# A gated cross-attention and expert kernel: another order of the first loads, and identity transposes in the prologue and the first steps

**Profile.** One profiled execution on the slowest core, in us unless ns is written; L12 is line 12 of the kernel. 1 busy time (PEld: TensorE's weight loads), 2 busy tenths in 40 slices (PEclk: granted clock), 3 DMA queues, 4 the chain that ended last, 5 costly groups with the idle time before them and its releaser, 6 DMA issues.

```text
span 273.6 us, 7115 instructions; the slowest of 8 cores (270.1 to 273.6 us)
## 1 busy us (share of the span) xinstructions
PE 242.7 (89%) x2790; PEld 190.3 (70%) x2790; DVE 217.2 (79%) x397; ACT 189.8 (69%) x341; POOL 159.5 (58%) x173
## 2 busy tenths in 40 slices
PE   6496799999999799999698999998979796999994
PEld 6473477788687486766476777586747486999983
DVE  4767978667979879887986977878889995469994
ACT  1537668867867668877677788757685788437683
POOL 4522860428897899788776299429599020024543
PEclk9869669999999889999999899898999999999999
DMA  6999897997999974999999998999999899200000
GB/s 162 290 331 196 171 225 147 234 154 133 168 172 237 186 161 97 139 211 216 181 161 272 180 239 171 182 200 136 290 128 284 116 191 143 31 4 2 4 2 15
DMA packets 138778, 44.90 MB, mean 164 GB/s; under 512 B 123910, under 2 KB 137722, under 8 KB 138618
## 3 DMA queue, kind: packets, MB, share of 16 engines
q1 hardware_dynamic: 124586, 36.16, 73.7%
q10 hardware_dynamic: 14160, 8.30, 12.9%
HBM read 13.56 MB, written 0.10 MB: 50 GB/s over the span
## 4 chain that ended last, share of the span: by engine, by line
PE 51%; DVE 17%; DMA 12%; ACT 8%; issue 6%; SPq 3%; POOL 0%; POOLq 0%; ACTq 0%; DVEq 0%
PE banks L701 7%; DMA wraw<-Plo 6%; PE banks L703 6%; PE banks L722 6%; PE banks L702 6%; PE banks L723 6%; PE banks L724 6%; DVE Plo L1158 5%; DVE negm L1175 5%; PE banks L667 4%; DMA pt_first<-Plo 3%; PE banks L619 3%; DMA first_raw<-in_ctx_main 3%; SPq L439 2%; DVE first_raw L1213 2%
## 5 line engine op out<-in xcount | busy, mean ns | idle before, releaser
L1175 DVE TENSOR_REDUCE negm<-banks 128x1 f32<-128x1444 f32 (+3 forms) x40 | 67.8, 1695 | 27.3 <-PE banks L703 27.2
L1158 DVE SCALAR_TENSOR_TENSOR Plo<-prob,rinv,Phi 128x1444 f16<-128x1444 f32 (+3 forms) x40 | 77.4, 1934 | 0.7 <-DMA wraw<-Plo 0.6
L939 ACT ACTIVATE prob<-banks,negm 128x1444 f32<-128x1444 f32 (+3 forms) x40 | 59.7, 1493 | 22.8 <-DVE negm L1175 21.2
L910 ACT ACTIVATE Phi<-prob,rinv 128x1444 f16<-128x1444 f32 (+3 forms) x40 | 61.1, 1527 | 14.4 <-DVE rinv L1167 14.1
L722 PE MATMUL banks<-pt_first,Xhi 128*128 128x128 f16 (+2 forms) x307 | 51.7, 219 | 5.2 <-DMA pt_first<-Plo 3.9
L701 PE MATMUL banks<-XThi,QThi 128*128 128x512 f16 (+4 forms) x134 | 49.3, 368 | 4.0 <-ACT prob L939 4.0
L723 PE MATMUL banks<-pt_first,Xhi 128*128 128x128 f16 (+2 forms) x307 | 51.6, 219 | 0.0
L724 PE MATMUL banks<-pt_first,Xlo 128*128 128x128 f16 (+2 forms) x307 | 51.5, 218 | 0.0
L703 PE MATMUL banks<-XThi,QTlo 128*128 128x512 f16 (+4 forms) x134 | 49.1, 367 | 0.0
L702 PE MATMUL banks<-XTlo,QThi 128*128 128x512 f16 (+4 forms) x134 | 49.1, 366 | 0.0
L722 PEld LDWEIGHTS banks<-pt_first,Xhi 128*128 128x128 f16 x307 | 30.1, 100 | 8.0 <-issue 5.3
(11 more groups left out here) (170 smaller groups left out, 597.4 us busy)
## 6 DMA issues: line engine op xcount, KB each, us to landing
wraw<-in_experts ACTq DMA_DIRECT2D x24, 256.0 KB, 4.8
wraw<-in_folds SPq DMA_DIRECT2D x1, 2048.0 KB, 16.3
space<-in_ctx_T ACTq DMA_DIRECT2D x2, 722.0 KB, 5.7
wraw<-in_folds SPq DMA_DIRECT2D x2, 512.0 KB, 8.5
rest_params<-in_rest_params SPq DMA_DIRECT2D x1, 708.0 KB, 18.1
space<-in_ctx_main SPq DMA_DIRECT2D x1, 704.0 KB
first_raw<-in_ctx_main ACTq DMA_DIRECT2D x2, 256.0 KB, 5.5
pt_first<-Phi SPq DMA_TRANSPOSE x27, 4.6
```

What stands on the lines that cost most here:

```text
L910: fn(Phi[:r, h, 0:keys], prob[:r, h, 0:keys], ACT.Copy, scale=rinv[:r, h:h + 1]).then_inc(S["hi_ready"], 1)
L939: fn(out, scores_of(g), ACT.Exp, bias=negm[:r, h:h + 1], accum_out=lsum[:r, h:h + 1]).then_inc(S["exp_done"], job.parts)
L1158: v.scalar_tensor_tensor(out=Plo[:r, h, cols], in0=prob[:r, h, cols], scalar=rinv[:r, h:h + 1], in1=Phi[:r, h, cols], op0=ALU.mult, op1=AL ...
L1175: v.reduce_max(negm[:r, h:h + 1], scores_of(g), AX.XY if job.lat else AX.X, negate=True).then_inc(S["negm_ready"], 1)
```

**Starting point.**

- median of 3 runs: 275.81 us (275.54 to 276.72)
- profiled execution: 275.77 us
- its span, slowest core (core 4): 273.6 us
- spans of the 8 cores: 270.1 to 273.6 us
- mean granted TensorE clock per core: 0.932 to 0.971
- busy share of TensorE, VectorE, ScalarE, GpSimd: 89%, 79%, 69%, 58%
- chain that ended last, by engine: TensorE 51%, VectorE 17%, DMA 12%, ScalarE 8%, issue 6%

**Reference program.**

```python
x = x + tanh(g_xattn[0]) * _L0_xattn_ref(ctx_1024, _layernorm(x), ...)   # 8 heads, keys: context and latents
x = x + tanh(g_ffn[0])   * _L0_ffn_ref(_layernorm(x), ...)               # three 128x128 products, tanh
x = x + tanh(g_xattn[1]) * _L1_xattn_ref(_layernorm(x), ctx_1024, ...)   # 16 heads
x = x + tanh(g_ffn[1])   * _L1_ffn_ref(_layernorm(x), ...)               # 8 experts, top 2
...
xn = layernorm(x, ln_m_w, ln_m_b)          # here x is the context, (16, 1444, 128)
ln = layernorm(latents, ln_l_w, ln_l_b)    # latents: the normalised x, (16, 100, 128)
q = ln @ Wq
kv = concatenate([xn, ln], axis=-2) @ Wkv
sim = einsum('bhid,bhjd->bhij', q, k);  attn = softmax(sim);  out = einsum('bhij,bhjd->bhid', attn, v)
```

**Modification.** The first loads are issued in another order and from other queues. Before, SyncE issued x, folds 0 to 7, context chunk 2, its tail; ScalarE issued chunks 0 and 1. Now SyncE issues x, chunk 1, folds 0 to 7; ScalarE issues chunk 0, chunk 2, and the tail after the padding is set. TensorE transposes the identity 30 instead of 26 times at the start, 16 more times between the pieces of the prologue, and 8 times between the two score parts of steps 1 and 2. The default bank of these transposes is bank 2 instead of bank 7 (`side`); in the steps it is `zbank`, which is first used in step 3.

```diff
@@ block.sync
             sp.dma_start(x[:NQ, :, :], a["x"]).then_inc(S["x_in"], 16)
+            rows = slice(*CHUNKS[1])
+            sp.dma_start(raw[0][:, rows, :], a["ctx_main"][0, :, rows, :]).then_inc(S["ctx_1"], 16)
             sp.dma_start(wraw[:, 0:8, :], a["folds"][:, 0:8, :]).then_inc(S["first_fold_in"], 16)
-            first, past = CHUNKS[2][0], KT - 1
-            sp.dma_start(raw[0][:, first:past, :], a["ctx_main"][0, :, first:past, :]).then_inc(S["ctx_2"], 16)
             sp.wait_ge(S["pad_ready"], 1)
-            sp.dma_start(raw[0][:KLAST, KT - 1, :], a["ctx_tail"][0]).then_inc(S["ctx_2"], 16)
@@ block.tensor
-            def keep_clock(n):
+            def keep_clock(n, bank=banks[:, 2, :]):
 
                 for _ in range(n):
-                    tr(side[:, 0:P], ident[:, :], ident[:, :])
+                    tr(bank[:, 0:P], ident[:, :], ident[:, :])
...
                     if e[1]:
-                        keep_clock(8)
+                        keep_clock(8, side)
...
                 for n, part in enumerate(parts_of(g)):
+                    if 1 <= g <= 2 and n == 1:
+                        keep_clock(8, zbank)
...
-            keep_clock(26)
+            keep_clock(30)
...
+            keep_clock(2)
             piece(PROLOGUE[0])
+            keep_clock(3)
             first_context(0)
+            keep_clock(5)
             pe.wait_ge(S["fold_done"], FIRST_FOLDS)
             piece(PROLOGUE[1])
             first_context(1)
+            keep_clock(4)
             first_context(2)
             piece(PROLOGUE[2])
+            keep_clock(2)
             for g in range(NT):
@@ block.scalar
-            for n in range(2):
-                rows = slice(*CHUNKS[n])
-                act.dma_start(raw[0][:, rows, :], a["ctx_main"][0, :, rows, :]).then_inc(S[f"ctx_{n}"], 16)
+            rows, past = slice(*CHUNKS[0]), KT - 1
+            act.dma_start(raw[0][:, rows, :], a["ctx_main"][0, :, rows, :]).then_inc(S["ctx_0"], 16)
+            first = CHUNKS[2][0]
+            act.dma_start(raw[0][:, first:past, :], a["ctx_main"][0, :, first:past, :]).then_inc(S["ctx_2"], 16)
+            act.wait_ge(S["pad_ready"], 1)
+            act.dma_start(raw[0][:KLAST, past, :], a["ctx_tail"][0]).then_inc(S["ctx_2"], 16)
             act.dma_start(norm_params[:, :], a["norm_params"][:, 4 * C:4 * C + NORM_COLS]).then_inc(S["norm_params_in"], 16)
```

**Outcome.** The edit saved 0.52% of the run time.

The changed kernel takes 274.35 us (median of 21 runs, 272.74 to 295.48) beside 275.87 us before (median of 21, 274.34 to 291.65). The ratio is 0.9948, with a 95% interval of 0.9927 to 0.997: faster by half a per cent, 1.5 us by the medians, where 4.5 us were forecast.

The account below looks back on a forecast made before the run. The change acts in the first 40 us; from about 50 us TensorE is nearly always busy. Gains of 1 + 2.3 + 2 less 0.5 make 4.8 us; shaded for uneven cores, 271.3 us from 275.8, range 268.3 to 274.6.

Parts of the forecast that it names:

- the loads: Start of the kernel: chunk 1 ahead of the folds runs statistics some 1.5 us earlier, folds 0.5 to 1 us later; 1 us net.
- the clock in the prologue: From 13 to 19.9 us, nearly all TensorE: identity transposes hold the clock, granted at 0.50 before; gain about 2.3 us.
- the clock in steps 1 to 3: Clock at 0.50 between 30 and 35 us is held; VectorE limits steps 1 and 2, only step 3 gains, about 2 us.
- the transposes themselves: Added transposes: 16 in the prologue charged 0.5 us; eight each in two steps fall into 1.8 us waits and cost nothing.
- the rival named ahead: Transposes cover too little of the gaps, clock falls, fillers cost double, later folds delay first copies: 277 us; chance of slower 0.05.
- whatever the start gains is kept: From about 50 us on TensorE is nearly always busy, so any gain in the first 40 us lasts to the end.

**Why the prediction was right or wrong.**

The direction was right, the size was not: 4.5 us were forecast, 1.5 us came (274.35 us beside 275.87). The sum was 1 us for the loads, 2.3 us for the clock in the prologue, 2 us for the clock in steps 1 to 3, less 0.5 us for the transposes themselves.

**The main cause: the prologue gained next to nothing.** It was to end 2.8 us earlier (1 for the loads, 2.3 for the clock, less 0.5). Its end is read at the first maximum of step 0. In the mean of the eight cores that came 0.6 us earlier in the profiled execution (19.6 us instead of 20.2), and in two further traces of the same kernel on two chips at 20.2 and 20.4 us. The step that failed is that the added transposes hold the clock there: it was held on some cores only. Four cores kept the granted clock at 1.00 and ended the prologue at 17.7 to 18.2 us, 2.3 us before that mean. The four others fell to 0.50 behind a wait of 2.8 to 4.2 us for the folding weights, ran part of the work behind it, added transposes included, at the lower level, and ended it at 20.4 to 22.6 us; before, the cores ended it at 19.5 to 21.5 us. In the two further traces six of eight cores lost the clock. Steps 0 to 3 gained 0.9 us in the mean of the cores, and 0.6 and 0.9 together are the 1.5 us measured; that they agree so well is partly luck, as the cores need 213 to 217 us from step 6 to the end.

The test was a kernel with 20 more identity transposes at the very start, which shorten that wait. The clock fell on none of eight cores in one trace and on two in another, the prologue ended at 19.1 and 19.5 us in the mean, and the kernel took 271.2 us on both chips, 0.9888 and 0.9824 of before. On the second of these chips the change itself took 272.67 us, 0.9921, and its prologue ended at 20.4 us in the mean. So losing the clock in the prologue cost the change some 1.5 us there, by three undisturbed runs (269.65 to 271.9 us) against eight (271.7 to 274.91 us). Why one core loses it and another doesn't is not settled by the length of the wait: in the three traces of the changed kernel one core lost it behind 1.36 us, and others kept it through 2.6 to 2.8 us.

**Loads, 1 us: wrong.** They gave no gain in time, and the prologue ended later with them. The statistics of context chunk 1 did start 1.8 to 3.1 us earlier. But the folding weights, which the forecast had 0.5 to 1 us later, came 1.3 us later in the mean of the cores and 2.9 us later on the worst (first folding product at 8.9 to 11.1 us, 7.8 to 9.8 before). With the new order of the loads alone, the prologue ended 0.7 us later in the mean of the cores (21.0 us) and the kernel took 275.05 us, 1.0014 (0.9972 to 1.0056) of before. With the order of before and all the transposes it took 271.91 us, the median of four runs from 269.43 to 274.54. From 3 to 12 us the DMA engines are busy nearly all the time (share 0.99 to 1.02 in the 3 us windows of before on core 4, 0.93 to 1.03 on all cores), so an order of issue decides which load is late, not whether one is. With the folds issued ahead of chunk 1, they were there at 7.7 to 9.6 us, and chunk 1 was waited for until 11.02 us on one core; the clock fell on five cores of eight and the kernel took 272.45 us, 0.9942 (0.99 to 0.9985), beside 271.79 us of the change. The page "DMA: Bandwidth & Descriptors" of the Trainium skill, section "Queues, rings and completion order", states that each DMA engine takes turns between the queues that have work for it; the runs fit it, in that chunk 1 came early or late by what stood ahead of it on its queue (statistics at 6.29 us on core 0 of the change, at 11.02 us on core 0 of the kernel with the folds ahead) while the other queue had loads as well, but none isolates it.

**Clock in steps 1 to 3, 2 us: right where it applied.** The eight transposes in each of two steps held the clock at 1.00, and the stretch from step 0 to step 3 fell from 18.4 to 18.7 us to 16.8 us on the four cores that had lost it. As forecast, it came with step 3 and not with steps 1 and 2: 6.1 us instead of 7.6 to 7.8 us between the maxima of steps 2 and 3. The other four had 16.8 us before, which was to be seen in the trace by looking at more than the slowest core, so the mean gain was 0.9 us. With those transposes left out the kernel took 275.86 us, slower than before (1.0047, 1.0011 to 1.0083), so the change's gain depends on them. Alone, however, they gave 0.9999 (0.9952 to 1.0047): from step 3 to step 6 five of eight cores then took 17.0 to 19.5 us instead of 15.9, and on each of these five TensorE waited 1.1 to 2.2 us for the transpose, by DMA, of the low halves of step 2's probabilities; on the two slowest of them the clock fell to 0.50 as well. By step 6 the mean of the cores stood at 54.0 us, as before the change, and the stretch behind the last step's maximum took 51.9 to 52.2 us on all eight cores, 50.5 to 50.8 us on seven of eight before. Why these waits are rarer with the rest of the change is not isolated.

**Price of the transposes, 0.5 us: not measured by itself, and plausible at full clock.** They take 0.13 us each there (eight in 1.04 us) and lie largely in waits; the wait for the exponential shrank from 1.85 to 0.97 us. On cores at the lower level they take 0.25 us (five in 1.27 us) and are on the path. That the clock falls all the same and each transpose then costs double was the rival named ahead, put at 277 us; it fits the cores that got slower, and the rest of the change more than paid for it.

**That whatever the start gains is kept.** Nothing was lost, but it isn't the whole account. The kernel with 20 more first transposes was 3.6 and 4.0 us under before at the end, while the first maximum of its step 6 came only 1.9 and 1.5 us earlier in the mean of the cores (52.1 and 52.5 us, 54.0 before). The kernel before was traced in the first comparison alone, so where the rest arises is not shown. And single cores change places: core 3 of the change left the prologue last, at 22.6 us, and was done at 268.1 us, 2.5 us ahead of core 0, which had left it at 21.6.

**What stays open.** The change measured 0.9948 in the first comparison (0.9927 to 0.997) and 0.9903 (0.9875 to 0.9931) and 0.9921 (0.9879 to 0.9964) when it was run again on two chips. In the first, the clock of die 1 was 0.94 in the mean from 120 to 220 us of the profiled execution, and in 17 of 20 runs the slowest core was one of die 1 (mean clock over the whole run 0.961, die 0 0.974). In the second both dies had 0.985, and the same window of core 4 had 1.00. But in the first comparison the kernel before had that fall too, on all eight cores (0.94 to 0.97), so it doesn't follow that it took part of the change's gain; what makes the three ratios differ is open. The page "TensorE: Matmul & The Clock Gate" of the Trainium skill, section "Seeing it yourself", describes a limiter that takes a whole die to 13/16 of the clock once three of its cores run dense matmuls; by that rule, the 0.81 at full TensorE load is no matter of gaps, and no transposes would help against it. The traces agree in the level. All four cores of die 1 were hit between 168 and 178 us in the change, but in the kernel before cores 0 and 1 had 0.81 from 151 to 166 us while cores 2 and 3 of the same die had 1.00.

**What to carry to other kernels.**

A gain that depends on the granted clock counts on the cores that get it, and the time of the kernel is that of its slowest core: read the stretch on all cores, before and after, price it by how many of them had the loss to begin with (four of eight in steps 0 to 3 here), and ask for the late arrivals of the awaited load, not the median one. Fill the wait ahead of a late arrival with enough work: with 20 further transposes the cores that kept the clock ended the prologue at up to 20.3 us instead of 18.5 at most, and the kernel still gained 1.5 us. Where the DMA engines are full, reordering the first loads only chooses which one is late; price it by the load that is put back.

**What the runs showed of the hardware.**

- The granted clock of TensorE fell from 1.00 (2.4 GHz) to 0.50 (1.2 GHz) in steps whose longest single wait was 1.8 us, with TensorE at work between the waits (on core 1 of the change without its step transposes it fell at 26.9 us, behind a wait of 1.81 us at 25.1). Eight transposes of 0.13 us in each such wait, which left 0.8 to 1 us of it, kept it at 1.00 through steps 1 and 2 on all eight cores in each of the eight traces that had them; later falls, from step 3 on, were left on single cores. "TensorE: Matmul & The Clock Gate" of the Trainium skill, section "What's actually happening", says that the lower level is the default and activity lifts it; the traces agree: the first 18 transposes of the opening row start 0.21 us apart on core 0 of the change, the last ten 0.11 us apart.
- Cores of one program on one chip differ by more than 2 us in when the same load lands: the folding weights were there at 8.9 us on one and at 11.1 us on another, and the clock made that into 4.9 us at the first maximum (17.7 and 22.6).
- At work without a pause, TensorE was still granted only 0.81, for 3 to 15 us at a time between 120 and 210 us, in the two traces of the first comparison: on all eight cores before, on the four of die 1 in the change. Windows of core 4 and core 2 of the change:

```profile
168.00:172.00 4.00, 4.00 (x49) 2.76 (x46) 3.16 (x6) 3.11 (x5) 3.42 (x3) 0.81 1.06 119
```

```profile
168.00:172.00 4.00, 2.61 (x21) 2.02 (x20) 3.96 (x5) 3.50 (x6) 0.76 (x1) 1.00 1.24 241
```
